# Scattering every gated expert tile into the output from the gather loop, instead of combining nodes at the end

## What was changed

The table `y_table`, its stores and the whole combination go (search for the rows on DVE, gathers on POOL, adds on DVE, loads and stores on SyncE). Every gated tile is added into `out` by a pair of adding scatters. Pairs 0 to 34 are issued in POOL's loop, that of tile i - 17 behind the 16 gathers of iteration i; the rest follow behind the loop. The tiles up to 36 keep one buffer `yg`, and the loop keeps one buffer of row numbers `tokn`.

```diff
+TLAG = CTX_IT + SEL0 + 5          # 4 + 8 + 5 = 17
...
 # POOL
+        def tile_out(j, source, tok=None):
+
+            pool.wait_ge(s_yg, j + 2)
+            if tok is None:
+                tok = toki[:, j, :]
+            else:
+                pool.wait_ge(s_tok, j + 1)
+            pool.wait_ge(s_out, 16 * j + 16 * SEL0 + 16 if not (isinstance(j, int) and j >= NSEL) else 16 * NT + 16)
+            pool.wait_ge(s_add, 32 * j + 16)
+            pool.sem_inc(s_hold, 1)
+            for a in range(2):
+                pool.indirect_dma_start(out=out[:, :], in_=source[:, a, :], in_offset=None, compute_op=ALU.add,
+                                        out_offset=bass.IndirectOffsetOnAxis(ap=tok[:, a:a + 1], axis=0)
+                                        ).then_inc(s_add, 16)
+
+        with pool.Fori(CTX_IT + 3, TLAG) as i:
             gathers(i, 0, lambda: scatters(i - (CTX_IT + 3)))
             gathers(i, 1)
...
+        with pool.Fori(TLAG, EIT) as i:
+            gathers(i, 0, lambda: scatters(i - (CTX_IT + 3)))
+            gathers(i, 1)
+            tile_out(i - TLAG, yg, tokn)
+        for m in range(EIT - CTX_IT - 3, NT):
+            if m - (EIT - CTX_IT - 3) + EIT - TLAG < NKEEP:
+                tile_out(m - (EIT - CTX_IT - 3) + EIT - TLAG, yg)
+            scatters(m)
+        for j in range(NKEEP, PAIRS):
+            tile_out(j, late[j - NKEEP])
+        pool.wait_ge(s_add, 32 * PAIRS + 16)
...
 # ACT, gated(j)
             if not (isinstance(j, int) and j >= NKEEP):
-                act.wait_ge(s_ys, 32 + 16 * j)
+                act.wait_ge(s_add, 32 * j + 16)
...
 # DVE
+        def tokens_next(j):
+
+            dve.wait_ge(s_add, 32 * j + 16)
+            dve.tensor_copy(tokn[:, :], toki[:, bass.ds(j, 1), :].rearrange("p a b -> p (a b)")).then_inc(s_tok, 1)
...
 # DVE, end of node(i, n, ..., j)
                 low_h(j, 2, h32, hhl)
                 low_h(j, 3, h32, hhl)
-            comb_add(combs[1])
+                if i is not None and not_first(j):
+                    tokens_next(j - 1)
```

More of the change, by code:

```diff
@@ L54 @@
 NLATE = PAIRS - NKEEP
[L55 to L60, removed]
+TLAG = CTX_IT + SEL0 + 5
 def program(nc, x, src, dst, edge_weight, gnn_W1, gnn_b1, gnn_W2, gnn_b2, Wqkv, Wout, gamma,
@@ L67, in program @@
     slots = nc.dram_tensor("slots", (NEXP * CAP + 2 * P, ROW), F32, kind="Internal").ap()
-    ytab = nc.dram_tensor("y_table", (YZ + 2 * P, D), F32, kind="Internal").ap()
     wtab1 = nc.dram_tensor("w1_table", (NEXP * P, 2 * W1N), F16, kind="Internal").ap()
@@ L71, in program @@
     with ExitStack() as part:
-        whole(nc, part, xn_table, xn16_table, slots, ytab, wtab1, wtab2, x, src, dst, edge_weight, gnn_W1, gnn_b1,
+        whole(nc, part, xn_table, xn16_table, slots, wtab1, wtab2, x, src, dst, edge_weight, gnn_W1, gnn_b1,
               gnn_W2, gnn_b2, Wqkv, Wout, gamma, Wr, br, ln_g, ln_b, ffn_W1, ffn_b1, ffn_W2, ffn_b2, out)
@@ L90, in __call__, with whole @@
         self.settle()
-def whole(nc, part, xn_table, xn16_table, slots, ytab, wtab1, wtab2, x, src, dst, edge_weight, gnn_W1, gnn_b1,
+def whole(nc, part, xn_table, xn16_table, slots, wtab1, wtab2, x, src, dst, edge_weight, gnn_W1, gnn_b1,
           gnn_W2, gnn_b2, Wqkv, Wout, gamma, Wr, br, ln_g, ln_b, ffn_W1, ffn_b1, ffn_W2, ffn_b2, out):
@@ L237, in whole @@
     gates = dabT[:, 600:600 + 2 * PAIRS].rearrange("p (s a) -> p s a", a=2)
-    toki = dabT[:, 320:320 + 2 * NLATE].bitcast(I32).rearrange("p (s k) -> p s k", k=2)
-    idxc = dabT[:, 360:360 + 2 * NT].bitcast(I32)
+    toki = dabT[:, 320:320 + 2 * PAIRS].bitcast(I32).rearrange("p (s k) -> p s k", k=2)
     slotall = dabT[:, 460:460 + 2 * NT]
-    shift = wallT[:, 0:2 * NKEEP].rearrange("p (k s) -> p k s", k=2)
-    placed = wallT[:, 100:100 + 2 * NT]
-    limit = dabT[:, 720:720 + 2 * NKEEP].rearrange("p (k s) -> p k s", k=2)
     g64 = dabT[:, 560:576].rearrange("p (c e) -> p c e", c=KC)
     bT = dabT[:, 576:592].rearrange("p (c e) -> p c e", c=KC)
+    tokn = dabT[:, 432:434].bitcast(I32)
     cur = sb("cur", [P, NEXP])
@@ L262, in whole @@
     xlp = acc_flat[:, 8704:9216].bitcast(F16).rearrange("p (h c n) -> p h c n", h=2, c=KC)
[L263 to L266, removed]
     late = [view[:, k * 2 * D:(k + 1) * 2 * D].rearrange("p (a d) -> p a d", a=2)
@@ L377, in whole @@
     s_xe, s_b2 = ([sem(f"s_{n}{h}") for h in range(2)] for n in ("tile_rows", "tile_b2"))
-    s_ys = sem("s_ystored")
+    s_add, s_tok = sem("s_added"), sem("s_tokens_next")
     s_Yh = sem("s_tile_Yhalf")
@@ L381, in whole @@
     s_Y, s_y1, s_yg, s_gt, s_gc = (sem(f"s_tile_{n}") for n in ("Y", "y1", "yg", "gates", "gc"))
[L382 to L386, removed]
+    s_list, s_pads, s_lc = sem("s_list"), sem("s_pads"), sem("s_lc")
     def not_first(j):
@@ L435, in _ @@
         expert_load(0)
-        for k in range(2):
-            sp.dma_start(ytab[YZ + k * P:YZ + (k + 1) * P, :], zeros[:, 0:D]).then_inc(s_ys, 16)
-        sp.dma_start(out[N:N + 2 * P, :].rearrange("(a p) d -> p a d", p=P), zeros[:, 0:D].unsqueeze(1).to_broadcast([P, 2, D])).then_inc(s_out, 16)
+        sp.dma_start(out[N:N + P, :], zeros[:, 0:D]).then_inc(s_out, 16)
         sp.sem_inc(s_table, 1)
@@ L505, in tile_rows @@
             sp.dma_start(xe[:, h, :, :], slots[bass.ds(r, 2 * P), :].rearrange("(a p) d -> p a d", p=P)).then_inc(s_xe[h], 16)
-        def y_store(j):
-            sp.wait_ge(s_yg, j + 2)
-            sp.dma_start(ytab[bass.ds(j * 2 * P, 2 * P), :].rearrange("(a p) d -> p a d", p=P), yg).then_inc(s_ys, 16)
         def expert_store(e):
@@ L519, in expert_store, with node @@
                 expert_load(e + 1)
-        def node(n, s=None, j=None, e=None, combs=(0, 0)):
+        def node(n, s=None, j=None, e=None):
             last = isinstance(n, int) and n == FULL
@@ L529, in node @@
                 x_load(n + 1)
-            comb_io(combs[0])
             node_store(n)
@@ L535, in node @@
                 tile_w2(j)
-                if not_first(j) and not (isinstance(j, int) and j > NKEEP):
-                    y_store(j - 1)
-            comb_io(combs[1])
             if e is not None:
                 expert_store(e)
[L542 to L564, removed]
         with sp.Fori(0, CTX_IT) as i:
@@ L582, in _ @@
         node(SEL0 + 1, s=1, j=0)
-        with sp.Fori(SEL0 + 2, FULL - 2) as n:
+        with sp.Fori(SEL0 + 2, FULL - 1) as n:
             node(n, s=n - SEL0, j=n - (SEL0 + 1))
[L585 to L590, removed]
+        for n in range(FULL - 1, NT):
+            node(n, s=n - SEL0, j=n - SEL0 - 1)
         tile_w2(NSEL - 1)
-        comb_io(COMBS[2][0])
         sp.wait_ge(s_list, 1)
@@ L602, in _ @@
         tile_rows(NSEL + 1, 0)
-        comb_io(COMBS[2][1])
         tile_w2(NSEL + 1, 0, e)
@@ L612, in _ @@
                 tile_rows(s + 3, (s + 1) % 2)
-            comb_io(3)
             if s + 2 < PAIRS:
                 tile_w2(s + 2, s % 2, e)
-            comb_io(1)
         sp.wait_ge(s_out, 16 * NT + 16)
-        for b in range(NB):
-            sp.wait_ge(s_cst[b], CS0[b] + 16 * -(-(NT - b) // NB))
         sp.wait_ge(s_w0, 32 * NEXP)
@@ L662, in _ @@
             pool.dma_start(slots[NEXP * CAP + k * P:NEXP * CAP + (k + 1) * P, :], padrow[:, k, :]).then_inc(s_sc[k], 16)
+        pool.dma_start(out[N + P:N + 2 * P, :], zeros[:, 0:D]).then_inc(s_add, 16)
         def low(g, h, tiles=4):
@@ L710, in _ @@
             gathers(i, 1)
-        with pool.Fori(CTX_IT + 3, EIT) as i:
+        def tile_out(j, source, tok=None):
[11 more added lines that the diff above has]
+                                        ).then_inc(s_add, 16)
@@ L750, in _ @@
-        pool.wait_ge(s_add, AD0 + 32 * NLATE)
     @block.scalar
@@ L956, in _ @@
         node(SEL0 + 1, SEL0, j=0)
-        with act.Fori(SEL0 + 2, FULL - 2) as n:
+        with act.Fori(SEL0 + 2, FULL - 1) as n:
             node(n, n - 1, j=n - (SEL0 + 1))
-        for n in range(FULL - 2, NT):
+        for n in range(FULL - 1, NT):
             node(n, n - 1, j=n - SEL0 - 1)
@@ L1153, in _ @@
         dve.sem_inc(s_gend, 1)
-        dve.memset(slotall[:, :], -1.0)
         GPH = HALF // GROUP
@@ L1291, in node_back @@
             if j is not None:
-                tile_gates(j, 0, j - NKEEP if isinstance(j, int) and j >= NKEEP else None)
+                tile_gates(j)
             fill(i, 0, (2,))
@@ L1404, in low_h, with tile_gates @@
                 last.then_inc(s_hl, 1)
-        def tile_gates(j, h=0, post=None):
+        def tile_gates(j, h=0):
             g = gates[:, bass.ds(j, 1), :].rearrange("p a b -> p (a b)")
@@ L1411, in tile_gates @@
             ch(dve.tensor_tensor(g, g, xe[:, h, :, D + 3], ALU.mult))
-            if post is not None:
-                dve.tensor_scalar(toki[:, post, :], xe[:, h, :, D], 0.0, None, op0=ALU.add)
+            dve.tensor_scalar(toki[:, bass.ds(j, 1), :].rearrange("p a b -> p (a b)"), xe[:, h, :, D], 0.0, None, op0=ALU.add)
```

(65 more changed lines are left out.)

## What the kernel has to compute

```python
xn = _layernorm(x, axis=-1)
x = x + gnn(xn, src, dst, edge_weight, W1, b1, W2, b2) + mix(xn[None], Wqkv, Wout, gamma)[0]
x = x + ffn(_layernorm(x, axis=-1)[None], Wr, br, ln_g, ln_b, W1, b1, W2, b2)[0]
# gnn: neighbor = segment_sum(edge_weight[:, None] * xn[src], dst); two 256x256 products; leaky; row norm
# ffn:
probs = jax.nn.softmax(xt @ Wr + br, axis=-1)
top_p, top_idx = jax.lax.top_k(probs, 2)
weights = top_p / top_p.sum(axis=-1, keepdims=True)
xe = xn[None] * ln_g[:, None, :] + ln_b[:, None, :]
h = gelu(einsum('end,edh->enh', xe, W1) + b1)            # H = 1024
y = einsum('enh,ehd->end', h, W2) + b2
out = (weights[:, :, None] * take_along_axis(y_tok, top_idx)).sum(axis=1)
```

## Baseline

| what | us |
|---|---|
| median of 3 runs | 1884.93 |
| lowest, highest | 1880.22, 1885.21 |
| the profiled execution's own time | 1885.66 |
| span of the profile | 1883.5 |
| PE busy | 1455.2 (77%) |
| DVE busy | 1305.6 (69%) |
| POOL busy | 1152.1 (61%) |
| ACT busy | 809.5 (43%) |
| chain that ended last | PE 34%, DMA 18%, DVE 18%, issue 14%, POOL 6%, ACT 5% |

### Its profile

The page is one execution under the profiler, slowest core; times in us unless marked ns, Lnnn a source line. Parts: engine busy times, 40 slices in busy tenths (PEclk is TensorE's granted clock), DMA queues, the critical chain, the costliest instruction groups (busy, mean ns, idle before and its releaser), DMA issues.

```text
span 1883.5 us, 43760 instructions
## 1 busy us (share of the span) xinstructions
PE 1455.2 (77%) x13365; PEld 1204.6 (64%) x13365; DVE 1305.6 (69%) x4205; ACT 809.5 (43%) x1694; POOL 1152.1 (61%) x1101
## 2 busy tenths in 40 slices
PE   2449967877788988999889898988898675766910
PEld 1227746766577777777777787777777554655810
DVE  6965557777778888888888878888878875553400
ACT  1424423343355555555545555555555443433500
POOL 0436677777777777777777776777776433650344
PEclk9769967576778898888888988888888787887965
DMA  6654438778667777676776676677666657997833
GB/s 211 211 175 141 143 104 274 248 242 270 211 196 220 225 217 221 207 217 206 225 225 213 213 216 210 217 226 219 212 211 206 198 163 254 310 254 201 239 39 39
DMA packets 186776, 387.44 MB, mean 206 GB/s; under 512 B 28572, under 2 KB 135086, under 8 KB 170334
## 3 DMA queue, kind: packets, MB, share of 16 engines
q1 hardware_dynamic: 127292, 243.71, 40.4%
q0 software_dynamic: 55680, 140.18, 26.4%
q10 hardware_dynamic: 3746, 2.83, 0.5%
HBM read 313.62 MB, written 72.98 MB: 205 GB/s over the span
## 4 chain that ended last, share of the span: by engine, by line
PE 34%; DMA 18%; DVE 18%; issue 14%; POOL 6%; ACT 5%; SPq 2%; DVEq 2%; ACTq 0%; POOLq 0%
PE bank L1634 32%; DMA stage<-in_L_ffn_W_dram 5%; POOL got L692 4%; DMA out_dram<-acc 3%; DMA out_dram<-got,dabT 2%; DMA stage<-w_table 2%; POOL out_dram L748 2%; DMA out_dram<-arena,dabT 2%; PE bank L1878 1%; DMA got<-xn_table,idx 1%; DMA arena<-slots 1%; DVE arena L1421 1%; ACT arena L864 1%; ACT arena L874 1%; DVE st L1045 1%
## 5 line engine op out<-in xcount | busy, mean ns | idle before, releaser
L692 POOL DMA_INDIRECT got<-xn_table,idx x832 | 857.7, 1031 | 367.8 <-issue 231.0
L1634 PE MATMUL bank<-arena,stage 128*128 128x256 f16 x1968 | 286.3, 304 | 5.0 <-issue 5.0
L1634 PEld LDWEIGHTS bank<-arena,stage 128*128 128x128 f16 x1968 | 217.8, 112 | 64.7 <-issue 16.9
L1634 PE MATMUL bank<-hot,got 128*128 128x64 f16 x4992 | 190.8, 198 | 62.3 <-DMA got<-xn_table,idx 55.2
L1634 PEld LDWEIGHTS bank<-hot,got 128*128 128x128 f16 x4992 | 178.0, 102 | 81.1 <-DMA got<-xn_table,idx 66.3
L1634 PE MATMUL bank<-stage,arena 128*128 128x256 f16 x1968 | 223.1, 274 | 5.3 <-DMA stage<-w_table 5.3
L1634 PEld LDWEIGHTS bank<-stage,arena 128*128 128x128 f16 x1968 | 190.7, 98 | 28.0 <-issue 5.6
L864 ACT ACTIVATE arena<-bank,dabT 128x256 f32<-128x256 f32 x328 | 133.5, 473 | 55.9 <-PE bank L1634 55.0
L1176 DVE TENSOR_TENSOR hot<-mask,wT 128x512 f16<-128x512 f16 x210 | 144.4, 692 | 1.0
L722 POOL DMA_INDIRECT acc<-y_table,dabT x66 | 69.0, 1046 | 107.2 <-DVE acc L1478 74.2
L703 POOL DMA_INDIRECT slots<-row,slot x98 | 101.7, 1038 | 40.3 <-issue 28.9
(11 more groups left out here) (305 smaller groups left out, 3045.9 us busy)
## 6 DMA issues: line engine op xcount, KB each, us to landing
stage<-w_table SPq DMA_DIRECT2D x96, 1024.0 KB, 6.7
stage<-in_L_ffn_W_dram SPq DMA_DIRECT2D x16, 1024.0 KB, 11.5
w_table<-arena SPq DMA_DIRECT2D x16, 1024.0 KB
arena<-w_table SPq DMA_DIRECT2D x16, 1024.0 KB, 6.9
arena<-slots SPq DMA_DIRECT2D x56, 260.0 KB, 8.9
got<-xn_table,idx POOLq DMA_INDIRECT x832, 3.2
y_table<-xin SPq DMA_DIRECT2D x37, 256.0 KB, 5.3
arena<-in_L_ffn_b_dram SPq DMA_DIRECT2D x56, 128.0 KB, 7.0
```

Source lines behind the costliest of these rows:

```text
L692: pool.indirect_dma_start(out=got[h][:, k, :], out_offset=None, in_=xn16_table[:, :], in_offset=bass.IndirectOffsetOnAxis(ap=idx[h][:, k:k ...
L1634: return pe.matmul(o, lhsT, rhs, start=start, stop=stop, **kw)
```

## On the chip

New time over old: 1.190, so slower.

The changed kernel takes 2241.46 us (median of 4 runs, 2238.6 to 2243.41) against 1883.55 us for the kernel before (4 runs): ratio 1.190, 95% interval 1.188 to 1.192. It is 358 us slower.

What follows compares the result with a forecast made beforehand. The prediction took a serial chain in each loop iteration (list, eight gathers, scatter pair, rest of the node) to bound the kernel: 1885 + 455 for the loop - 100 for the end = 2240 us, range 2130 to 2340.

Steps and rivals of the forecast that it cites:

- That each iteration becomes one chain of list, gathers, pair and landing: POOL's loop: scatters of tile j-1 stand behind gathers whose list DVE writes just before waiting, so list, gathers, pair run serially.
- That DVE goes on 14 us later and 13 of them count, 35 times, 455 us: In the loop: DVE goes on at 1225.3 instead of 1211.1 us, about 1 us idle anyway; 35 iterations x 13 us = +455 us.
- the 1 us that was taken off as idle time that DVE had anyway: DVE in the loop: of the 14 us delay about 1 us was idle anyway, so 13 us an iteration counted.
- 18.1 had been added up: In the loop: second list at 1207.21, gathers through at 1218.5, plus 0.3 and 6.5, so DVE goes on at 1225.3 us.
- That the end gains 100 us: Kernel's end: late scatters run beside the tiles, plus 30 us for faster late tiles and no index search; about -100 us.
- a fall from 84 to 12 had been forecast: After PE is done by 1800 us: 84 us of serial scatters would run beside the tiles, with some 12 us left.
- the undersized term: Late tiles: 19 us each while the combination runs, 11.5 us near the end; index search gone too; 30 us gained.
- The rival, that POOL is ahead and the pair costs only its issue, ending near 1820 us: In the loop: the wait is already met, so only issue, 2 x 1.85 us against POOL's slack, counts; chance of faster 0.03.
- the 3 us that the rival counted on: POOL's slack in the loop: some 3 us, set by the rival against the pair's issue of 2 x 1.85 us.

## Looking back

### Why the prediction was right

The kernel became 358 us slower, 1883.6 to 2241.5 us; 2240 us had been forecast. The main cause: the scatters of tile j-1 were placed behind the second group of eight gathers, the indices of those gathers are written by DVE just before it waits for these very scatters, and ACT waits for them too. With that one line moved ahead of the second group, and everything else as in the changed kernel, the time fell from 2241.5 to 1868.9 us, slightly below the kernel before (ratio 0.990, interval 0.987 to 0.993).

- **That each iteration becomes one chain of list, gathers, pair and landing.** Right. In the trace of the changed kernel DVE writes the list of indices for the second group of gathers at 1406.28 us, POOL issues the pair at 1417.72, and DVE and ACT go on at 1423.54 and 1423.53. The loop's period went from 25.4 to 39.7 us. POOL, the engine that was given more work, was busy for a smaller share of the time than before: in 600 us of the loop 329 us, where it had been 432 (21.8 us of a longer iteration, where it had been 18.3). That is the sign of a closed circle of waits, as opposed to an engine with too much to do.
- **That DVE goes on 14 us later and 13 of them count, 35 times, 455 us.** The mechanism and the count were right: DVE waited in each of 35 iterations, 13.3 us on average (465.7 us). The term was 45 us too small, for the last list came 500.5 us later, 14.3 us an iteration. What was mis-sized is the 1 us that was taken off as idle time that DVE had anyway. No such saving appeared. From that list to DVE's copy of the next tile's row numbers, which waits for the pair, it took 17.3 us (1406.28 to 1423.54), where 18.1 had been added up, but then about half a microsecond of idle time, with nothing shown to wait for, stood before the next list and again before the add into `acc` that follows it. In the loop these are 17.9 and 18.6 us, 35 times each; before, the add had 1.0 us of it in all and the list none. Together with DVE's wait that is 501 us.
- **That the end gains 100 us.** Right in kind, 45 us too small: 419.9 us became 275.3. The time behind PE's last matmul, in which little but scatters was left, fell from 86 us to 16, where a fall from 84 to 12 had been forecast. From the last list to PE's last matmul the kernel gained the other 74 us (333.7 to 259.4), where 30 were forecast: this is the undersized term. PE had waited there 45.6 us for expert weights and 34.1 us for tile rows, and now 7.3 and 17.4; all its idle time fell from 89 to 30 us, and for as many matmuls (1928) it was busy for 229 us instead of 245, at a mean granted clock of 1.00 instead of 0.90 while the late tiles ran. The combination's loads and gathers shared the DMA engines with those loads (the engines' busy share was 0.95 from 1650 to 1700 us). That this caused the waits is argued and not shown, for no run put the combination back by itself.
- **The hit within 2 us is luck.** The loop lost 45 us more and the end gained 45 us more than forecast, and the two errors cancel. The mechanism is no luck.
- **The rival, that POOL is ahead and the pair costs only its issue, ending near 1820 us.** It needed POOL ahead at the end of the second group, and it never was: DVE had to wait in all 35 iterations. Its price was low as well; by its own terms it comes to 1885 + 35 x 0.7 - 100 = 1810 us. With the pair moved ahead of the second group the period is 28.9 us, 3.1 above the 25.8 us of the same order with the scatters left out, while the issue of a pair is 1.64 + 1.58 + 2 x 0.30 = 3.8 us. So only 0.7 us of it was hidden, and not the 3 us that the rival counted on: DVE still waited for the landing in 18 of the 35 iterations, 101.2 us in all, and POOL, idle for lists and slots for 2.1 us an iteration before, was still idle for 1.9.
- **The scatters themselves as the cause.** Ruled out as the main one. With only 2 of 128 rows in each scatter, in the same place, the kernel still took 2190.3 us; with those two-row scatters moved, 1829.2 us. Place is worth 373 us with full scatters and 361 us with nearly empty ones. With full pairs in the better place they cost 116 us (1868.9 against 1752.7 us with none), of which 40 us go with the rows.

The account of the measured time, step by step: the combination and the stores for it removed and the late scatters overlapped, with no scatters in the loop, -135 us (1887.6, the kernel before measured beside these runs, to 1752.7); scatter pairs +116 us (to 1868.9); their place +373 us (to 2241.5). In sum this is +354 us, beside 358 us measured directly, where the kernel before took 1883.6 us.

The Trainium skill, "DMA: Bandwidth & Descriptors", section "Rules for kernel authors", says that an accumulating DMA reads its destination and writes it later with nothing held in between, and that one must wait for the earlier DMA's semaphore. No run here tried it without the wait; the kernels all keep the pairs in series. That wait on POOL is not what cost the time: POOL waited 17.3 us in all for a landing, 4 times, all of them behind the loop. The costly waits were those for the single buffers `yg` and `tokn`.

What stays open: a second buffer for the gated tile and its tokens, with the pair left behind the gathers, was not tried. By the chain it would do what the moved line did, but that is argued and not shown. Nor was it measured which of ACT's and DVE's wait would hold the loop if the other were gone.

### What to carry to other kernels

Before work is added to a queue, ask who will wait for it and what stands ahead of it there; if what stands ahead needs something that the waiting engine writes only a moment before, the wait is paid in full in every iteration, however idle the queue looks. The sum that found this is short: the time at which the last input ahead is written, plus the length of what stands ahead, plus the new work and its landing, less the time at which the waiting engine would have gone on. Then try the place first: one line moved half an iteration earlier gave back 373 us where the whole change had lost 358, with the same work.

### What the runs showed of the hardware

- **A semaphore raised by POOL's sequencer comes before gathers that stand ahead of it.** The scatter pairs in the loop were left out, and POOL raised a semaphore in their place behind the eight gathers. DVE was released by it at 1229.9 us, while the third gather ran and before the fourth began at 1230.60. This increment cost 54 us in all (1806.6 us, against 1752.7 with the increment ahead of the second group), a pair of two-row scatters in the same place 361 us (2190.3 against 1829.2). Whoever puts a bare increment in the place of an operation, to measure a wait, measures another wait.
- **A scatter of two rows holds POOL nearly as long as one of 128.** In the loop, behind the eight gathers, the median was 1.37 us with two rows and 1.61 us with 128; a plain gather of 128 rows took 0.95 us. The landing shrinks more: in the iterations shown, from the end of the second issue to DVE's next work, it was 2.3 us (1421.24 to 1423.54) with 128 rows and 1.4 us (1426.68 to 1428.08) with two.
- **TensorE's granted clock fell with the stops, and the matmuls lost nothing by it in sum.** Its mean from 700 to 1300 us was 0.74 in the changed kernel, with PE busy for 343 us of 600, and 0.87 before, with 544 us. It lies between the two levels of 1.2 and 2.4 GHz. In one iteration it was 1.00 from 1390 to 1410 us, 0.50 from 1417 to 1424 us, where PE did nothing, still 0.50 to 1430 us, and 0.96 in the 10 us behind that. Twelve matmuls of an expert product took 2.77 us right behind the stop (from 1428.10 us) and 1.47 us at 1431.12 us. Yet over the whole loop with nodes 8131 matmuls took 810.3 us, and 816.9 us (8130) before. So the loop's loss is waiting and not slower matmuls.
